# Queries of the first six heads in four PSUM banks, four of them issued between two steps of the latent stage

**Profiler page.** One profiled execution on the slowest core, in us unless ns is written; L12 is line 12 of the kernel. 1 busy time (PEld: TensorE's weight loads), 2 busy tenths in 40 slices (PEclk: granted clock), 3 DMA queues, 4 the chain that ended last, 5 costly groups with the idle time before them and its releaser, 6 DMA issues.

```text
span 1108.0 us, 17485 instructions
## 1 busy us (share of the span) xinstructions
PE 966.7 (87%) x5345; PEld 725.7 (65%) x5345; DVE 679.5 (61%) x1381; ACT 495.9 (45%) x1689; POOL 574.1 (52%) x541
## 2 busy tenths in 40 slices
PE   6997799999979889989889898989678789799975
PEld 3656567777757657667667665767456567588765
DVE  1246366667688697678687679777353762244431
ACT  1222155655555455554545454555353353244540
POOL 1111354555567675766666758676366675133330
PEclk8877699999999999999999999999888799899998
DMA  9994146665524423523433444431111222023326
GB/s 282 253 253 139 34 138 204 195 194 174 153 81 113 135 81 96 159 80 87 129 114 96 136 134 110 118 95 49 39 48 49 59 68 58 1 82 91 102 71 229
DMA packets 79354, 130.97 MB, mean 118 GB/s; under 512 B 10624, under 2 KB 47936, under 8 KB 79264
## 3 DMA queue, kind: packets, MB, share of 16 engines
q1 hardware_dynamic: 62800, 82.76, 27.3%
q0 software_dynamic: 16464, 47.10, 13.7%
HBM read 71.98 MB, written 41.06 MB: 102 GB/s over the span
## 4 chain that ended last, share of the span: by engine, by line
PE 46%; POOL 20%; issue 16%; DVE 12%; DMA 3%; ACT 2%; SPq 0%; POOLq 0%; DVEq 0%; ACTq 0%
PE ps L1377 41%; POOL qa L625 6%; POOL p L630 4%; PE ps L1537 2%; POOL hs L675 2%; DMA qs<-qt 2%; DVE qt L847 2%; DVE nmax L853 1%; PE ps L1755 1%; POOL wo L697 1%; DVE ps L1064 1%; DVE qa L844 1%; PE ps L1779 1%; POOL mw L689 1%; POOL v L658 1%
## 5 line engine op out<-in xcount | busy, mean ns | idle before, releaser
L630 POOL TENSOR_TENSOR p<-p,pinv 128x512 f32<-128x512 f32 x128 | 133.1, 1040 | 203.9 <-DVE pinv L860 203.7
L1226 ACT ACTIVATE p<-ps,nmax 128x128 f32<-128x128 f32 x512 | 181.2, 368 | 122.3 <-DVE nmax L853 121.2
L625 POOL TENSOR_TENSOR qa<-qa,qs 128x512 f32<-128x512 f32 x128 | 163.6, 1278 | 49.5 <-DMA qs<-qt 49.4
L1377 PEld LDWEIGHTS ps<-ka,qa 128*128 128x128 f32 x1024 | 140.6, 199 | 3.8
L1377 PE MATMUL ps<-ka,qa 128*128 128x128 f32 x1024 | 138.7, 280 | 0.0
L844 DVE TENSOR_TENSOR qa<-ps,rope 128x512 f32<-128x512 f32 x128 | 87.0, 679 | 79.3 <-PE ps L1377 79.0
L1240 ACT ACTIVATE oTh<-ps 128x256 fp32r<-128x256 f32 x128 | 49.1, 384 | 188.1 <-PE ps L1377 188.1
L1537 PE MATMUL ps<-ident,p 128*128 128x128 f32 x512 | 83.6, 287 | 53.4 <-POOL p L630 53.1
L1377 PE MATMUL ps<-qn1h,mw 128*128 128x512 f32 x256 | 118.5, 463 | 11.7 <-DVE qt L847 8.0
L1537 PEld LDWEIGHTS ps<-ident,p 128*128 128x128 f32 x512 | 58.6, 143 | 94.0 <-POOL p L630 77.0
L1226 ACT ACTIVATION_READ_ACCUMULATOR p<-ps,nmax 128x1 f32 x512 | 104.9, 205 | 0.0
(11 more groups left out here) (230 smaller groups left out, 1988.9 us busy)
## 6 DMA issues: line engine op xcount, KB each, us to landing
mw<-mws POOLq DMA_DIRECT2D x24, 1024.0 KB, 5.5
hs<-hrow SPq DMA_DIRECT2D x64, 258.0 KB, 8.8
qs<-qt SPq DMA_DIRECT2D x256, 64.0 KB, 2.0
wo<-wos POOLq DMA_DIRECT2D x24, 512.0 KB, 4.1
mws<-mw SPq DMA_DIRECT2D x8, 1024.0 KB, 8.2
raw_m<-in_head SPq DMA_DIRECT2D x8, 896.0 KB, 6.3
raw_v<-in_head SPq DMA_DIRECT2D x8, 640.0 KB, 6.5
rows<-hs SPq DMA_DIRECT2D x39, 129.0 KB, 2.1
```

What stands on the lines that cost most here:

```text
L625: pool.tensor_tensor(query, query, qs[:, job % 2, :], ALU.subtract).then_inc(q_set, 1)
L630: pool.tensor_tensor(p[:, n % 2, :, :], p[:, n % 2, :, :], pinv[:, n % 2, :].unsqueeze(2).to_broadcast([128, HG, S]), ALU.mult).then_inc(s ...
L1226: last = act.activation(p[:, n % 2, hd, :], bank(S_BANK + n % 2)[:, hd * S:hd * S + S], ACT.Exp, bias=nmax[:, n % 2, hd:hd + 1], accum_out ...
L1377: return pe.matmul(out, lhsT, rhs, start=start, stop=stop, **kw)
```

**Timings so far.**

- median of 3 runs: 1115.09 us (1111.41 to 1115.64)
- the profiled execution, its own time: 1109.87 us
- its span: 1108.0 us
- TensorE matmuls busy: 966.7 us, 87%
- VectorE busy: 679.5 us, 61%
- GpSimd busy: 574.1 us, 52%
- ScalarE busy: 495.9 us, 45%
- chain that ended last, by engine: TensorE 46%, GpSimd 20%, issue 16%, VectorE 12%

**Computes.**

```python
# x [16,128,256]; attention: 32 heads, query latent 192, key/value latent 64, rotary 64, head 128
x = x + attn(layernorm(x))          # the change is in here
x = x + wkv(layernorm(x), ctx)      # recurrence over the 128 positions, max-stabilised
x = x + moe(layernorm(x))           # 8 experts, 2 of them per token, and a shared one

def attn(h):                        # rms_norm has a weight
    q   = rms_norm(h @ q_a_w) @ q_b_w           # per head 128 without, 64 with rotation
    ckv = h @ kv_a_w; c_kv, k_rot = ckv[..., :64], ckv[..., 64:]
    kv  = rms_norm(c_kv) @ kv_b_w               # per head: k_pass 128, v 128
    q_rot, k_rot = rope(q_rot), rope(k_rot)
    scores = (q_pass @ k_pass.T + q_rot @ k_rot.T) * 192 ** -0.5   # causal
    return softmax(scores) @ v @ o_w

def wkv(k, v):                      # w = -exp(time_decay), u = time_first
    # step: ww = u + k; q = max(pp, ww); y = (exp(pp-q)*aa + exp(ww-q)*v) / (exp(pp-q)*bb + exp(ww-q))
    #       then aa, bb, pp are carried on with w in the same way
```

**Modification.**

- A query of the first six jobs goes to bank 4, 5, 6, 7, 4 or 6, and no longer all to bank 5. Jobs 0 to 3 wait for no emptied bank, job 4 for one taken query, job 5 for three.
- TensorE issues queries 0 to 3 in pass u == NCH of the latent loop, which is ahead of the transposes of the last chunk's ckn (pass NCH + 1); jobs 4 and 5 stay where all six were.
- VectorE waits for all of those transposes (ckvT_done) ahead of its first take_query. It makes the recurrence's constants between take_query(3) and take_query(4).
- The functions absorb_outputs, queries, batch, scores, transpose_probs, weigh_values and project_outputs are moved up in TensorE's program, unchanged but for the lines shown.

```diff
+FIRST_BANKS = (4, 5, 6, 7, 4, 6)
+FIRST_FREE = (0, 0, 0, 0, 1, 3)
...
+        def query_bank(job):
+
+            return bank(FIRST_BANKS[job] if job < LEAD else Q_BANK)
...
@@ VectorE @@
-            dve.wait_ge(iota_set, 1)
-            link(dve.tensor_copy(cf[:, :], ci[:, :]))
...
-            link(dve.memset(g[:, :, 0:1], 0.0))
-            dve.sem_inc(wkv_ready, 1)
...
-                dve.tensor_tensor(by_b(qa[:, par, job % HG, :]), by_b(bank(Q_BANK)), over_b(rope[:, 0, :]), ALU.mult
+                dve.tensor_tensor(by_b(qa[:, par, job % HG, :]), by_b(query_bank(job)), over_b(rope[:, 0, :]), ALU.mult
...
-                dve.tensor_tensor(by_b(qt[KVLR:, job % 2, :]), by_b(bank(Q_BANK)[KVLR:, :]), over_b(rope[KVLR:, 1, :]),
+                dve.tensor_tensor(by_b(qt[KVLR:, job % 2, :]), by_b(query_bank(job)[KVLR:, :]), over_b(rope[KVLR:, 1, :]),
...
-            for job in range(LEAD):
+            def recurrence_constants():
+
+                dve.wait_ge(iota_set, 1)
+                link(dve.tensor_copy(cf[:, :], ci[:, :]))
+                dve.wait_ge(const_in, 16 * 5)
+                dve.tensor_scalar(earlier[:, :], maskf[:, :], -1.0, None, ALU.is_lt)
+                dve.wait_ge(decay_exp, 1)
+                link(dve.tensor_scalar(td[:, :], td[:, :], -1.0, None, ALU.mult))
+                link(dve.memset(wdec[:, :, :], 0.0))
+                for k in range(KT):
+                    real = wdec[:, WB * k:WB * (k + 1), 1:]
+                    dve.tensor_scalar(real, real, td[:, k:k + 1], None, ALU.add)
+                dve.memset(wdec[:, :, 0:1], NEG)
+                dve.memset(kp[:, :, 0:1], NEG)
+                dve.memset(e1b[:, :, 0:1], 0.0)
+                dve.memset(e2b[:, :, 0:1], 0.0)
+                link(dve.memset(g[:, :, 0:1], 0.0))
+                dve.sem_inc(wkv_ready, 1)
+
+            dve.wait_ge(ckvT_done, NCH)
+            for job in range(HG):
+                take_query(job)
+            recurrence_constants()
+            for job in range(HG, LEAD):
                 take_query(job)
             negative_max(0)
...
@@ TensorE @@
-                now(pe, qt_set, job)
-                out = bank(Q_BANK)
+                now(pe, qt_set, FIRST_FREE[job] if job < LEAD else job)
+                out = query_bank(job)
...
                 if u < NCH:
                     latent_squares(u)
...
+                if u == NCH:
+                    pe.wait_ge(mwl_set, HG)
+                    for job in range(HG):
+                        queries(job)
+
 
             pe.wait_ge(ckv_set, NCH)
             pe.wait_ge(keys_set, NCH)
             pe.wait_ge(raw_set, NCH)
             pe.wait_ge(cast_set, 1)
-            for job in range(LEAD):
+            for job in range(HG, LEAD):
                 queries(job)
             scores(0)
```

More of the change, by code:

```diff
@@ L1444, in spread_norm @@
                 spread_chunk(bank(NORM_BANK), 0).then_inc(pr_done, 1)
[L1446 to L1485, removed]
             def absorb_outputs(grp):
@@ L1563, in project_outputs @@
                 last.then_inc(y_done, 1)
+            pe.wait_ge(const_set, 1)
+            means(0)
+            variances_chunk(0)
+            pe.wait_ge(ident_in, 16)
+            spread_norm(0)
+            pe.wait_ge(w_in, 16 * 5)
+            for u in range(NCH + 2):
+                if u + 1 < NCH:
+                    means(u + 1)
+                if u == NCH:
+                    pe.wait_ge(raw_set, NCH)
+                    pe.wait_ge(raw_m_in, 32)
+                    for i in range(HG):
+                        absorb_queries(i, bank(P_BANK + i), raw_m if i < 2 else raw_m1)
+                if u < NCH:
+                    pe.wait_ge(pxn_done, u + 1)
+                    now(pe, raw_set, u)
+                    project(u, qaw, 0).then_inc(qproj_done, 1)
+                if u >= 2:
+                    t = u - 2
+                    pe.wait_ge(ckn_set, t + 1)
+                    pe.wait_ge(qn_set, t + 1)
+                    for b in range(BC):
+                        last = pe.transpose(bank(RQ_BANK)[:, b * KVLR:(b + 1) * KVLR], ckn[:, b * S:(b + 1) * S],
+                                            ident[0:KVLR, 0:KVLR])
+                    last.then_inc(ckvT_done, 1)
+                if u + 1 < NCH:
+                    variances_chunk(u + 1)
+                if u < NCH:
+                    project(u, kvw, 2).then_inc(kproj_done, 1)
+                if 0 < u <= NCH:
+                    pe.wait_ge(lrinv_set, u)
+                    now(pe, ckv_set, u - 1)
+                    spread_chunk(bank(RQ_BANK), BC).then_inc(qr_done, 1)
+                    now(pe, ckn_set, u - 1)
+                    spread_chunk(bank(RK_BANK), 2 * BC).then_inc(kr_done, 1)
+                if u + 1 < NCH:
+                    spread_norm(u + 1)
+                if u < NCH:
+                    latent_squares(u)
+                if u == NCH:
+                    pe.wait_ge(mwl_set, HG)
+                    for job in range(HG):
+                        queries(job)
             pe.wait_ge(ckv_set, NCH)
```

**Forecast.** It took a chain between engines, six heads' queries through one PSUM bank, to bound the first scores: 11.6 us earlier, less some 1.5 us for half clock, about 10 us gained, giving 1105 us, 1099 to 1111 in 8 cases of 10.

**After the run.** The edit saved 1.5% of the run time.

| | before | after |
|---|---|---|
| median of the first comparison, 4 runs each | 1115.37 us (1111.41 to 1116.20) | 1098.08 us (1097.21 to 1098.72) |
| ratio of that comparison, 95% interval | | 0.9849 (0.983 to 0.9868) |
| median with more executions on one chip | 1112.92 us (1108.86 to 1117.94, 17 runs) | 1102.42 us (1098.86 to 1104.91, 6 runs) |
| ratio of that comparison, 95% interval | | 0.990 (0.9871 to 0.9928) |
| profiled execution, its span | 1108.0 us | 1096.9 us |

The kernel became faster in both comparisons, by 17.3 us of the medians in the first and by 10.5 us in the longer one. The two spans differ by 11.1 us.

What follows compares the result with a forecast made beforehand.

Steps and rivals of the forecast that it cites:

- the queries through one bank: Start of attention: one PSUM bank serves six heads in turn, so scores start only at 129.73 us, 22.6 us after the first query.
- the four early queries: Ahead of the last chunk's turns: four queries at full clock, about 1.25 us each, ending near 106.5 us; VectorE busy until 107.
- the turn of halves by DMA, with two buffers: From VectorE's first reads to the scores: sets the pace, head 0 5.4 us, head 2 9.4, head 3 10.9; scores near 118 us.
- TensorE, idle ahead of the scores: At the first scores: TensorE, idle before them, may stay longer at half clock; some 1.5 us taken off the gain.
- 11.6: At the first scores: they begin near 118 us instead of 129.73, 11.6 us earlier, before the 1.5 us is taken off.
- the whole of it reaches the end: Behind the first scores: everything is a pipeline started by them, so the gain of about 10 us should reach the end.
- the level from which the 10 us were taken: Whole kernel: the median of three executions, 1115.09 us, from which a gain of about 10 us gave the forecast 1105 us.

**Why the prediction missed its range, and what it had right.**

- That the queries through one bank bound the start of attention: right. Before the change, each of six queries was 2.5 us of matmuls at the half clock (granted clock 0.51 on average from 120 to 132 us), then VectorE's two products of 0.7 us, then the next; 4.07 us a round, and the scores started 32.0 us after TensorE began to spread the last normalising factors, just ahead of this stage. With the change it is 20.3 us. Four banks without the early issue gave 8.75 us of this 11.7 us; one query issued early with a single bank, and VectorE's constants moved behind its first four reads, gave 2.45 us. With everything changed but the constants left in front, 2.4 us were lost again.
- That the four early queries would run at full clock and be done as VectorE came free: right. They took 1.3 us each (estimate 1.25), and VectorE went on with 0.21 us idle. The granted clock was 0.78 and then 1.00 in those 6 us, TensorE having come into them without a pause. The ground given for it was thin: the 0.91 read in this stretch of the kernel before stands over 3 us with 0.49 us of matmuls in them, and a second execution of the same program shows 0.50 there.
- That the turn of halves by DMA, with two buffers, would set the pace from there: right, with its size. The forecast was 10.9 us from VectorE's first product on a query to the scores; it took 10.89 (108.47 to 119.36). The chain after the change goes through two of these DMAs, 1.98 and 2.05 us, and GpSimd's sums of 1.3 us behind them.
- That TensorE, idle ahead of the scores, would cost 1.5 us more at half clock: half right, and the term was mis-sized. TensorE did stay slow for longer: its matmuls reached full speed 4.3 us after the start of the first scores (119.36 to 123.61), against 2.0 us before (129.73 to 131.74). But the chain lost nothing by it: from the first scores to the first scaled probabilities it was 4.83 us before (129.73 to 134.56) and 4.87 after (119.36 to 124.23), and to the second ones it was 3.84 us more in both. So the forecast of 10 us of gain, 11.6 less this 1.5, comes nearer to the 10.5 us of the medians than its working deserves.
- That the whole of it reaches the end, since all that follows is a pipeline started by those scores: right. In the traces the first scaled probabilities were 10.3 us earlier and the end 11.1 us; in between the lead moved from 10.0 to 13.3 us. With VectorE's first read of a query held back so that the scores came 13.3 us later, the kernel took 1115.73 us instead of 1102.42, against 1112.92 for the kernel before (the interval of that difference goes from 1.3 us less to 3.6 us more), so the whole gain was gone.
- The step that failed was the level from which the 10 us were taken, and the width put around it. The gain was read from a profiled execution that took 1109.87 us, below every timed one, and was then taken from the median of three executions, 1115.09 us, 5.2 us higher. The forecast so became 1105 us, 1099 to 1111, and the first comparison measured 1098.08. The profiled execution of the changed kernel took 1098.72 us, 11.15 less than the profiled one of before; from its own level of 1109.87 the same 10 us would have given 1099.9. With more executions the kernel before has a median of 1112.92 us and lies between 1108.86 and 1117.94, and the changed one 1102.42 us, between 1098.86 and 1104.91: the gain is 10.5 us of the medians, ratio 0.990 (0.9871 to 0.9928). Both medians of the first comparison, of four executions each, lay off these in opposite directions, 2.5 us above and 4.3 us below, and its interval of 0.983 to 0.9868 leaves out the 0.990.

The main cause of the outcome: the first four heads' queries no longer pass through one PSUM bank in rounds of 4.07 us, so the first scores, and with them the whole pipeline of attention, start 11.7 us sooner after the latent stage. Of the 17.3 us of the first comparison the longer one bears out 10.5; for the other 6.8 no cause is shown. A mere draw of executions is an unlikely account of all of it, since all four times of the changed kernel in the first comparison (1097.21 to 1098.72 us) lie below the lowest of its six later ones (1098.86); whether the chip or the occasion of the first comparison differed stays open. What makes one execution of the same program longer is seen in the traces as stretches at a lower granted clock, each longer by 1.6 to 3.5 us, of which a part is made up again later, and in one of them as a transfer that came 2.0 us late ahead of the fall. Why the clock falls after a wait of TensorE in one execution and not after the same wait in the next stays open.

**What to carry to other kernels.**

Where a pipeline is filled by several jobs through one PSUM bank, count the round (fill, empty, hand back) times the jobs: other banks that lie idle at that moment take the round off the chain, and the next limit is to be worked out from the rows with its own buffers, here a DMA of 2 us behind two buffers. Time in which TensorE waits ahead of such a fill is good for its first jobs, but with one bank only a single job fits there, and the reader of that bank must be free as well: issuing early was worth 2.4 us only together with VectorE's constants moved out of the way. Before a change of 1% is sized, ask how far apart executions of the unchanged program lie; four of each were too few here. And take the level of a forecast from the same execution as its gain, or widen the range by the distance between the two.

**What the runs showed of the hardware.**

TensorE's speed at the start differs between executions of one program, and the column of the granted clock can hide it. Eight matmuls and then the 3 us around them (columns as in the other stretches), first in the first execution of the kernel before and then in the second:

```profile
15.95 2.05 PE L1377 MATMUL ps<-ident,prinv 128*128 128x128 f32 x8 [1.47 <-POOL prinv L604]
```

```profile
15.00:18.00 3.00, 2.05 (x8) 1.78 (x8) 0.00 (x0) 0.00 (x0) 0.80 (x1) 0.50 1.00 367
```

```profile
16.71 2.04 PE L1377 MATMUL ps<-ident,prinv 128*128 128x128 f32 x8 [1.47 <-POOL prinv L604]
```

```profile
15.00:18.00 3.00, 1.53 (x8) 1.47 (x8) 0.16 (x1) 0.00 (x0) 1.04 (x1) 1.00 1.02 398
```

The same eight matmuls take the same time where the column has 0.50 and where it has 1.00, so that 1.00 can't be read as full speed; eight matmuls of the same shape (ident,sig, at 803.98 us) took 1.05 us. Over the first 30 us the column has 0.83 in the first execution and 1.00 in the second, and yet the first is the quicker: eight matmuls with the query weights (xc,qaw) take 3.60 us in it and 4.37 in the other, and it is 1.3 us ahead when the last factors are spread (97.69 and 99.01). At the start of a trace the durations of equal matmuls tell the speed, and the column doesn't. The Trainium skill, "TensorE: Matmul & The Clock Gate", part 1 on the clock gate, says that the number of matmuls that a kernel runs cold at its start changes from run to run; the trace agrees, by the 3.60 and 4.37 us. The same part of the Trainium skill gives the clock gate two states, 1.2 and 2.4 GHz; the stretches agree, with 0.50 and 1.00 at either level and means such as 0.78 where both fall into one stretch.

What I had not expected is that this goes on for the whole span: in a kernel whose TensorE is busy for 87% of the time, a stretch in the midst of attention took 1.6 or 3.5 us longer in one execution than in another, and 17 executions lay over 9 us.

The changed kernel has TensorE idle for 3.46 us ahead of its first scores, and its matmuls were at full speed 4.3 us after the start of these (granted clock 0.68 on average from 120 to 126 us, and 1.00 from 126). What follows the first scores there is VectorE's and ScalarE's work on them, and the first and second scaled probabilities came no later for TensorE's slower matmuls.
